# One attention and feed-forward layer on one core: P V and W_o taken whole in fp32 in the output's product

## The chip, the core and the metric

The kernel runs on one core of one Trainium2 chip. The metric is the device time of one execution in microseconds (us), the median of several runs. The core has a TensorE (PE; its weight loads are listed apart, as PEld), a VectorE (DVE), a ScalarE (ACT), a GpSimd (POOL) and a SyncE (SP) that here only issues DMAs. Each engine works through its own list of instructions in order, and semaphores order them against each other.

## The reference

Eight batches of 256 tokens, model width 128, 16 heads of 64, hidden width 512, everything in fp32:

```python
xn = layernorm(x)
h_in = layernorm(xn) * ln_w + ln_b
q, k, v = h_in @ W_q + b_q, h_in @ W_k + b_k, h_in @ W_v + b_v
pattern = softmax(where(causal, q k^T / 8, -inf))
z = pattern @ v
attn = einsum('bqhe,hed->bqd', z, W_o) + b_o
h = relu(xn @ quantize(W1)^T + b1)
ffn = h @ quantize(W2)^T + b2          # quantize gives -1, 0 or 1
out = x + attn + ffn
```

## The kernel before

**Split products.** A product in fp32r (a reduced fp32 that TensorE takes in one record of the trace) loses the low bits of its operands. So most products are made of parts: an operand `a` is kept as `a_hi` (rounded to fp32r) and `a_lo = a - a_hi`, and the product is `lo*hi + hi*lo + hi*hi`, three fp32r matmuls into one PSUM bank. The projections (`project`, L781 to L783) and V (`values`, L802 to L804) are made so from batch 1 on. Batch 0 has no parts of the weights yet and takes whole fp32 operands (L777, L798). Scores (L816) and P V (`heads`, L854 and L858) are whole fp32 throughout. A whole fp32 matmul of the code shows as two records in the trace.

**The output's product.** One PSUM bank per batch collects W2 h and W_o z, 128 x 256. Step `oa` (`first_output`) makes the eight matmuls of W2 (L912) and then those of head pairs 0 to 3 (L915 to L917, three per pair). Step `ob` (`last_output`, L924 to L926) makes pairs 4 to 7, and the last batch splits it into `ob` and `oc`. Its operands are `zT_hi`, copied by ACT from P V's bank (`copy_heads`, L497, one instruction of 128 x 512 for a duo of pairs), `zT_lo`, subtracted by DVE from the same bank (`low_heads`, L616), and `wo_hi` and `wo_lo`, made once by ACT (L547) and POOL (L459). The bank of P V is free for its next user when `zT_lo` is done (semaphore `z_lo`).

**The way of a head pair.** PE makes the scores (`s`), DVE adds the mask and takes the maximum (`m`, L597), ACT takes the exponential (`e`, L485, L487), DVE the inverse of the sums (`i`, L604), POOL multiplies (`p`, L308, L309), DVE turns 32 x 32 blocks (`t`, L610), SP issues four DMAs for two pairs that bring the blocks in place in `pT` (`d`, L345), and PE makes P V (`z`).

**The order.** Each engine follows a list written by hand: a HEAD for batches 0 and 1, a PLAN repeated for batches 2 to 6, and a TAIL for batch 7. A word is a step with its index; `+` and `-` name the next and the previous batch, and `:n` on PE is the bank. In the PLAN each engine mixes two batches: PE does z1, z2, z3, oa and ob of the batch before between the scores and projections of this one, and DVE does z1, z2 and z3 of the batch before and z0 of this one between the maxima.

Of the kernel before, what the change touches and what calls it, by code (L numbers as in the profile page):

```python
# [5 lines left out]
F32 = mybir.dt.float32  # L6
# [4 lines left out]
P = 128  # L11
# [43 lines left out]
PE_TAIL = ("pr4:2 s1 z1-:3 v0:0 s2 pr5:1 pr6:0 s3 z2-:2 s4 pr7:3 s5 z3-:1 oa-:0 f0:3 s6 s7 f1:1 v1:3 v2:2 v3:1 "  # L55
           "ob- z0:3 z1:2 tw6:1 tn3:0 tw7:3 z2:1 z3:0 oa:2 ob oc")
ACT_HEAD = ("wh0 wh1 pr0 pr1 wh2 wh3 xn e0 e1 pr2 e2 e3 pr3 aa e4 e5 pr4 e6 e7 pr5 pr6 e8 xh+ e9 f0 pr7 e10 e11 "
            "pr0+ e12 f1 e13 pr1+ e14 z0 xn+ e15 pr2+ oh e0+ e1+ pr3+ e2+ e3+ pr4+ z1 wh4 e4+ pr5+ e5+ e6+ pr6+ "
            "z2 e7+ f0+ wh5 z3 e8+")
ACT_PLAN = ("pr7- e9- e10- e11- xh f1- e12- e13- z0- pr0 e14- pr1 e15- xn pr2 e0 z1- e1 pr3 pr4 e2 e3 pr5 pr6 e4 "  # L60
            "e5 e6 e7 z2- z3- f0 e8")
ACT_TAIL = ("pr7- e9- e10- e11- xh f1- e12- e13- z0- pr0 e14- pr1 e15- pr2 xn e0 pr3 e1 z1- pr4 e2 e3 e4 e5 pr5 "
            "e6 e7 pr6 pr7 e8 z2- e9 z3- e10 e11 f0 f1 e12 e13 e14 e15 z0 w6 w7 z1 z2 z3")
DVE_HEAD = ("lz nh xb wl0 wl1 m0 m1 xn v0 m2 i0 m3 ln+ v1 i1 t0 m4 m5 m6 v2 th i2 m7 te0 m8 m9 i3 t1 v3 xh+ m10 "
# [3 lines left out]
DVE_PLAN = ("m1 xn z1- m2 t7- m3 v0 ln+ i0 i1 m4 v1 m5 t0 i2 m6 m7 t1 t2 z2- m8 z3- m9 m10 i3 v2 m11 o- i4 t3 xh+ "  # L68
            "m12 m13 v3 m14 i5 i6 m15 z0 t4 t5 m0+ i7 t6")
DVE_TAIL = ("m1 xn m2 t7- m3 i0 v0 m4 m5 z1- m6 i1 m7 i2 t0 m8 t1 m9 i3 m10 t2 m11 i4 t3 z2- i5 z3- t4 m12 t5 m13 "  # L70
            "m14 v1 i6 m15 v2 v3 i7 o- q7 z0 n3 z1 z2 z3 o")
POOL_HEAD = ("hs np wl2 wl3 p0 ln+ p1 p2 p3 xl+ p4 h0 p5 h1 p6 p7 ol p0+ p1+ wl4 ln++ wl5 p2+ p3+ h0+ xl++ p4+ p5+ "
             "p6+ p7+ h1+")
POOL_PLAN = ("p0 p1 p2 ln+ p3 xl+ p4 p5 p6 p7 h0 h1")
POOL_TAIL = ("p0 p1 p2 p3 p4 p5 h0 h1 p6")
# [44 lines left out]
def attention_ffn_kernel(nc, x, xT, w_q, w_k, w_v, w_o, w1T_in, w2T_in, columns, outT):  # L120
# [3 lines left out]
    with ctx:  # L124
# [15 lines left out]
        whi = {n: sb(f"w{n}_hi", [P, H * E], F32R) for n in "qkv"}  # L140
        wlo = {n: sb(f"w{n}_lo", [P, H * E], F32R) for n in "qkv"}
        wo = sb("wo", [P, PAIRS, D])
        wo_hi = sb("wo_hi", [P, PAIRS, D], F32R)
        wo_lo = sb("wo_lo", [P, PAIRS, D], F32R)
        w1T_raw = sb("w1T_raw", [D, FF])
        w2T_raw = sb("w2T_raw", [P, FC * D])
        w1T = sb("w1T", [D, FC, P], F32R)
# [25 lines left out]
        hT = sb("hT", [P, FC, S])  # L173
        hT_hi = sb("hT_hi", [P, FC, S], F32R)
        hT_lo = sb("hT_lo", [P, FC, S], F32R)
        zT_hi = sb("zT_hi", [P, PAIRS, S], F32R)
        zT_lo = sb("zT_lo", [P, PAIRS, S], F32R)
        xT_cur = sb("xT_cur", [D, 2, S])
        out_sb = sb("out_sb", [D, 2, S])
        scratch = out_sb[:, :, :].rearrange("d n s -> d (n s)")  # L180
# [35 lines left out]
        wo_hi_done = sem("wo_hi_done")  # L216
# [4 lines left out]
        z_hi = sem("z_hi")  # L221
        f_done = sem("f_done")
        xh_hi = sem("xh_hi")
        xn_hi = sem("xn_hi")
# [27 lines left out]
        wo_lo_done = sem("wo_lo_done")  # L252
        spread_done = sem("spread_done")
        rstd_done = sem("rstd_done")
        rstd_first = sem("rstd_first")
# [108 lines left out]
        def _(pool):  # L364
# [77 lines left out]
            for kind, index, b, _ in POOL_STEPS:  # L442
                if kind == "ln":
                    norms(b)
                elif kind == "hs":
                    first_heads_scale()
                elif kind == "np":
                    first_plain_norm()
                elif kind == "xl":
                    low_input(b)  # L450
                elif kind == "p":
                    divide(b, index)
                elif kind == "h":
                    hidden(b, index)
                elif kind == "wl":
                    low_part(nc.gpsimd.tensor_tensor, pool, index)
                else:
                    pool.wait_ge(wo_hi_done, 1)
                    nc.gpsimd.tensor_tensor(wo_lo[:, :, :], wo[:, :, :], wo_hi[:, :, :].bitcast(F32),  # L459
                                            ALU.subtract).then_inc(wo_lo_done, 1)  # L460

        @block.scalar
        def _(act):
# [30 lines left out]

            def copy_heads(b, duo):
                wait(act, z_psd, PAIRS // 2 * b + duo + 1)
                nc.scalar.activation(zT_hi[:, 2 * duo:2 * duo + 2, :], halves("z", duo, b), ACT.Copy).then_inc(z_hi, 1)  # L497

            def hidden(b, n):
                wait(act, f_psd, 2 * b + n + 1)  # L500
# [23 lines left out]
            for kind, index, b, _ in ACT_STEPS:  # L524
                if kind == "pr":
                    if (b, index) == (0, 0):
                        act.wait_ge(vec_in, 16)
                    project(b, index)
                elif kind == "e":
                    exponentials(b, index // 2, index % 2)  # L530
                elif kind == "z":
                    copy_heads(b, index)
                elif kind == "f":
                    hidden(b, index)
                elif kind == "xh":
                    heads_input(b)
                elif kind == "xn":
                    hidden_input(b)
                elif kind == "w":
                    copy_wide(index)  # L540
                elif kind == "wh":
                    high_part(index)
                elif kind == "aa":
                    prepare_ffn()
                else:
                    act.wait_ge(wo_in, 16)
                    nc.scalar.activation(wo_hi[:, :, :], wo[:, :, :], ACT.Copy).then_inc(wo_hi_done, 1)  # L547

        @block.vector
        def _(dve):  # L550
# [125 lines left out]
            for kind, index, b, _ in DVE_STEPS:  # L676
# [44 lines left out]
        def _(pe):  # L721
# [182 lines left out]
            def first_output(b):  # L904
                dst = bank("oa", 0, b)[:, 0:S]
                if b == 0:
                    pe.wait_ge(tern_ready, 2)
                    pe.wait_ge(wo_lo_done, 1)
                wait(pe, h_ready, 2 * b + 2)
                for hid in (hT_hi, hT_lo):  # L910
                    for c in range(FC):
                        nc.tensor.matmul(dst, w2T[:, c, :], hid[:, c, :], start=(hid is hT_hi and c == 0), stop=False)  # L912
                wait(pe, z_lo, PAIRS // 2 * b + 2)
                for p in range(PAIRS // 2):
                    nc.tensor.matmul(dst, wo_lo[:, p, :], zT_hi[:, p, :], start=False, stop=False)  # L915
                    nc.tensor.matmul(dst, wo_hi[:, p, :], zT_lo[:, p, :], start=False, stop=False)
                    nc.tensor.matmul(dst, wo_hi[:, p, :], zT_hi[:, p, :], start=False, stop=False)  # L917

            def last_output(b, duos):
                dst = bank("oa", 0, b)[:, 0:S]  # L920
                for p in range(2 * duos.start, 2 * duos.stop):
                    if p % 2 == 0:
                        wait(pe, z_lo, DUOS * b + p // 2 + 1)
                    nc.tensor.matmul(dst, wo_lo[:, p, :], zT_hi[:, p, :], start=False, stop=False)  # L924
                    nc.tensor.matmul(dst, wo_hi[:, p, :], zT_lo[:, p, :], start=False, stop=False)
                    last = nc.tensor.matmul(dst, wo_hi[:, p, :], zT_hi[:, p, :], start=False, stop=(p == PAIRS - 1))  # L926
# [98 lines left out]
```

## Time and profile before

| | us |
|---|---|
| median of 3 runs | 227.62 (227.01 to 228.51) |
| the profiled execution's own time | 227.57 |
| its span (first to last instruction) | 225.8 |

| engine | busy us | share of the span | instructions |
|---|---|---|---|
| PE | 216.5 | 96% | 2646 |
| PEld | 182.9 | 81% | 2646 |
| DVE | 201.5 | 89% | 776 |
| ACT | 195.4 | 87% | 733 |
| POOL | 184.8 | 82% | 363 |

The ends of matmuls are modelled and they are pipelined, so a duration of PE is not the time that a record takes from the next one; what a record costs in a stream is the distance from its start to the next start. The granted clock of TensorE is at full in all 40 slices of the page.

### The profile page before, as it was taken

Reading aid. Unit: us, or ns where it says so; the run is one execution under the profiler, and the core shown is the slowest. Engines: PE = TensorE matmul, PEld = TensorE weight load, DVE = VectorE, ACT = ScalarE, POOL = GpSimd, SP = SyncE. Lnnn points to the kernel's source line nnn. Section 1 sums busy time; section 2 is a strip of 40 time slices with the busy share of each in tenths; the row PEclk is TensorE's granted clock in tenths of the full one; section 3 lists DMA queues with packets and bytes.
Section 4 is the critical chain, followed back from the end, with each engine's and each line's share of the span. In section 5 each row is a group of like instructions: output and inputs, shape, how many; then the busy total and the mean of one; then the engine's idle time right before and its main releaser. Section 6 shows DMA issues by size and latency. Waiting matters only on the chain.

```text
span 225.8 us, 7611 instructions
## 1 busy us (share of the span) xinstructions
PE 216.5 (96%) x2646; PEld 182.9 (81%) x2646; DVE 201.5 (89%) x776; ACT 195.4 (87%) x733; POOL 184.8 (82%) x363
## 2 busy tenths in 40 slices
PE   7899799899999999999999998999999999999995
PEld 5667688788789888888889887988889889779874
DVE  3499979999999999989999999899999999999961
ACT  0899999987897999979998999979999799998850
POOL 5789999999967968997889978899789978987800
PEclk9999999999999999999999999999999999999999
DMA  5980576634667555735766465646756456848810
GB/s 155 300 247 3 116 167 141 140 66 126 142 139 142 119 117 137 154 104 149 165 142 142 104 131 133 144 103 142 172 127 169 73 137 134 180 105 192 207 41 23
DMA packets 24022, 30.66 MB, mean 136 GB/s; under 512 B 2608, under 2 KB 23088, under 8 KB 23984
## 3 DMA queue, kind: packets, MB, share of 16 engines
q1 hardware_dynamic: 23840, 30.16, 56.9%
q8 instruction: 21, 0.34, 0.6%
q14 instruction: 17, 0.14, 0.2%
q10 hardware_dynamic: 144, 0.02, 0.0%
HBM read 4.73 MB, written 1.05 MB: 26 GB/s over the span
## 4 chain that ended last, share of the span: by engine, by line
PE 41%; POOL 20%; ACT 15%; DVE 12%; DMA 6%; issue 2%; SPq 2%; POOLq 0%; DVEq 0%
PE s_ps L816 8%; PE m_ps L854 7%; POOL prob L309 5%; ACT prob L485 5%; DMA pT<-blocks 4%; POOL prob L308 4%; ACT prob L487 4%; DVE s_ps L597 4%; PE m_ps L781 4%; DVE blocks L610 4%; POOL xn_cur L388 3%; PE m_ps L858 3%; PE m_ps L782 3%; PE m_ps L783 3%; ACT qk L474 2%
## 5 line engine op out<-in xcount | busy, mean ns | idle before, releaser
L485 ACT ACTIVATE prob<-s_ps,neg_max 128x256 f32<-128x256 f32 x128 | 69.3, 541 | 10.5 <-DVE neg_max L597 10.3
L597 DVE CUSTOM_DVE_ANT_0 s_ps<-s_ps,causal 128x256 f32<-128x256 f32 x128 | 54.7, 427 | 8.3 <-PE s_ps L816 8.1
L309 POOL TENSOR_SCALAR prob<-prob,inv_sum 128x256 f32<-128x256 f32 x126 | 61.6, 489 | 0.0
L610 DVE STREAM_TRANSPOSE blocks<-prob 128x768 f32<-128x768 f32 x62 | 58.8, 962 | 0.8 <-POOL prob L309 0.3
L308 POOL TENSOR_SCALAR prob<-prob,inv_sum 128x128 f32<-128x128 f32 x126 | 48.1, 382 | 13.4 <-DVE inv_sum L604 13.3
L487 ACT ACTIVATE prob<-s_ps,neg_max 128x128 f32<-128x128 f32 x128 | 55.4, 433 | 0.0
L816 PE MATMUL s_ps<-qk 64*64 64x64 f32 (+2 forms) x1280 | 46.7, 278 | 0.8 <-ACT prob L487 0.7
L816 PEld LDWEIGHTS s_ps<-qk 64*64 64x64 f32 x1280 | 39.1, 132 | 9.7 <-issue 4.7
L854 PE MATMUL m_ps<-pT,v 128*64 128x256 f32 x256 | 40.0, 388 | 2.5 <-DMA pT<-blocks 2.5
L597 DVE CUSTOM_DVE_ANT_0 s_ps<-s_ps,causal_first 128x128 f32<-128x128 f32 x128 | 42.3, 331 | 0.0
L474 ACT ACTIVATE qk<-m_ps,vecs 128x256 f32<-128x256 f32 x64 | 34.9, 546 | 2.0 <-PE m_ps L783 1.6
L597 DVE DVE_READ_ACCUMULATOR2_ANT neg_max<- 128x1 f32 x256 | 36.1, 141 | 0.0
L476 ACT ACTIVATE qk<-m_ps,vecs 128x256 f32<-128x256 f32 x64 | 35.3, 553 | 0.0
L487 ACT ACTIVATION_READ_ACCUMULATOR prob<-s_ps,neg_max 128x1 f32 x128 | 34.6, 270 | 0.0
L485 ACT ACTIVATION_READ_ACCUMULATOR prob<-s_ps,neg_max 128x1 f32 x128 | 33.7, 263 | 0.0
L858 PEld LDWEIGHTS m_ps<-pT,v 128*64 128x64 f32 x256 | 19.1, 137 | 8.5
L858 PE MATMUL m_ps<-pT,v 128*64 128x128 f32 x256 | 25.2, 273 | 0.0
L616 DVE TENSOR_TENSOR zT_lo<-m_ps,zT_hi 128x512 fp32r<-128x512 f32 x32 | 21.9, 686 | 2.7 <-ACT zT_hi L497 2.4
L497 ACT ACTIVATE zT_hi<-m_ps 128x512 fp32r<-128x512 f32 x32 | 20.7, 647 | 3.6 <-PE m_ps L858 3.5
L622 DVE COPY v<-m_ps 128x512 f32<-128x512 f32 x32 | 21.6, 678 | 0.3 <-PE m_ps L804 0.3
L439 POOL TENSOR_TENSOR hT_lo<-hT,hT_hi 128x512 fp32r<-128x512 f32 x16 | 20.7, 1291 | 1.3
L854 PEld LDWEIGHTS m_ps<-pT,v 128*64 128x64 f32 x256 | 15.1, 136 | 5.4 <-issue 3.3
(122 smaller groups left out, 524.4 us busy)
## 6 DMA issues: line engine op xcount, KB each, us to landing
pT<-blocks SPq DMA_DIRECT2D x124, 192.0 KB, 3.6
xT_cur<-in_xT SPq DMA_DIRECT2D x8, 128.0 KB, 2.2
outT<-out_sb SPq DMA_DIRECT2D x8, 128.0 KB, 1.7
x_all<-in_x SPq DMA_DIRECT2D x1, 768.0 KB, 8.5
wv_raw<-in_w_v SPq DMA_DIRECT2D x2, 256.0 KB, 5.4
wo<-in_w_o SPq DMA_DIRECT2D x1, 512.0 KB, 6.5
x_all<-in_x SPq DMA_DIRECT2D x2, 128.0 KB, 3.8
wq_raw<-in_w_q SPq DMA_DIRECT2D x2, 128.0 KB, 2.7
```

The lines of the kernel that those rows point to most:

```text
L308: op(first, first, inv_sum[:, j, 2 + h:3 + h], 0.0, ALU.mult, ALU.add)
L309: last = op(later, later, inv_sum[:, j, h:h + 1], 0.0, ALU.mult, ALU.add)
L474: nc.scalar.activation(qk[:, j, 0, :], halves("pr", pair, b)[:, 0, :], ACT.Identity, bias=vecs[:, BQ + pair:BQ + pair + 1])
L476: last = nc.scalar.activation(qk[:, j, 1, :].rearrange("e (g j k) -> e g j k", g=TILES, j=QT), halves("pr", pair, b)[:, 1, :].rearrange("e ...
L485: nc.scalar.activation(later, s_ps[:, pair % 2, h, 0:S].rearrange("p (g j k) -> p g j k", g=TILES, j=QT), ACT.Exp, bias=neg_max[:, j, h:h ...
L487: nc.scalar.activation(first, s_ps[:, pair % 2, h, S:W].rearrange("p (j k) -> p j k", j=QT), ACT.Exp, bias=neg_max[:, j, 2 + h:3 + h], sca ...
L597: last = nc.vector.tensor_tensor_reduce(out=sc, in0=sc, in1=mask, scale=-SCALE, scalar=-MASKED, op0=ALU.add, op1=ALU.min, accum_out=neg_ma ...
L610: nc.vector.transpose(blocks[:, duo, :, n, :, :], prob[:, pair % NBUF, :, :, :, :] .rearrange("p h j g k -> p (j g) h k")).then_inc(turned, 1)
L616: nc.vector.tensor_tensor(zT_lo[:, both, :], halves("z", duo, b), zT_hi[:, both, :].bitcast(F32), ALU.subtract).then_inc(z_lo, 1)
L816: return nc.tensor.matmul(at[side * E:side * E + E], qk[rows, j, 0, places], keys[rows], start=True, stop=True)
L854: nc.tensor.matmul(dst[h * E:h * E + E, n, :], v[:, 0, cols], turned_parts(n, h)[0], start=True, stop=False)
L858: last = nc.tensor.matmul(dst[h * E:h * E + E, n, P:S], v[:, 1, cols], turned_parts(n, h)[1], start=False, stop=True)
```

## The change

`zT_hi` and `zT_lo` become one fp32 tile `zT`, written by the same ACT copy (its semaphore is now `z_done`). `low_heads` and its 32 instructions on DVE go. `wo_hi` and `wo_lo` and the two instructions that make them go. PE multiplies whole `wo` by whole `zT` in fp32, one matmul of the code for a pair where there were three. PE's waits on `z_lo` become waits on `z_done`. The lists of ACT and POOL lose one word each (`oh`, `ol`), those of DVE all words `z`; PE's and SP's lists stay as they are.

```diff
-DVE_PLAN = ("m1 xn z1- m2 t7- m3 v0 ln+ i0 i1 m4 v1 m5 t0 i2 m6 m7 t1 t2 z2- m8 z3- m9 m10 i3 v2 m11 o- i4 t3 xh+ "
+DVE_PLAN = ("m1 xn m2 t7- m3 v0 ln+ i0 i1 m4 v1 m5 t0 i2 m6 m7 t1 t2 m8 m9 m10 i3 v2 m11 o- i4 t3 xh+ m12 m13 v3 "
...
-        zT_hi = sb("zT_hi", [P, PAIRS, S], F32R)
-        zT_lo = sb("zT_lo", [P, PAIRS, S], F32R)
+        zT = sb("zT", [P, PAIRS, S])
...
-                nc.scalar.activation(zT_hi[:, 2 * duo:2 * duo + 2, :], halves("z", duo, b), ACT.Copy).then_inc(z_hi, 1)
+                nc.scalar.activation(zT[:, 2 * duo:2 * duo + 2, :], halves("z", duo, b), ACT.Copy).then_inc(z_done, 1)
...
-                    pool.wait_ge(wo_hi_done, 1)
-                    nc.gpsimd.tensor_tensor(wo_lo[:, :, :], wo[:, :, :], wo_hi[:, :, :].bitcast(F32),
-                                            ALU.subtract).then_inc(wo_lo_done, 1)
...
-                    act.wait_ge(wo_in, 16)
-                    nc.scalar.activation(wo_hi[:, :, :], wo[:, :, :], ACT.Copy).then_inc(wo_hi_done, 1)
...
-            def low_heads(b, duo):
-                wait(dve, z_hi, PAIRS // 2 * b + duo + 1)
-                both = slice(2 * duo, 2 * duo + 2)
-                nc.vector.tensor_tensor(zT_lo[:, both, :], halves("z", duo, b), zT_hi[:, both, :].bitcast(F32),
-                                        ALU.subtract).then_inc(z_lo, 1)
...
             def first_output(b):
                 if b == 0:
                     pe.wait_ge(tern_ready, 2)
-                    pe.wait_ge(wo_lo_done, 1)
+                    pe.wait_ge(wo_in, 16)
...
-                wait(pe, z_lo, PAIRS // 2 * b + 2)
+                wait(pe, z_done, PAIRS // 2 * b + 2)
                 for p in range(PAIRS // 2):
-                    nc.tensor.matmul(dst, wo_lo[:, p, :], zT_hi[:, p, :], start=False, stop=False)
-                    nc.tensor.matmul(dst, wo_hi[:, p, :], zT_lo[:, p, :], start=False, stop=False)
-                    nc.tensor.matmul(dst, wo_hi[:, p, :], zT_hi[:, p, :], start=False, stop=False)
+                    nc.tensor.matmul(dst, wo[:, p, :], zT[:, p, :], start=False, stop=False)
```

`last_output` changes in the same way.

On PE, in HEAD, PLAN and TAIL alike, step `oa` stood as follows between the scores and the hidden product (w2T is the feed-forward's weight):

```order
L912 MATMUL m_ps<-hT_hi,w2T 128x256 x4
L912 MATMUL m_ps<-hT_lo,w2T 128x256 x4
L915 MATMUL m_ps<-zT_hi,wo_lo 128x256
L916 MATMUL m_ps<-zT_lo,wo_hi 128x256
L917 MATMUL m_ps<-zT_hi,wo_hi 128x256
```

The last three rows come four times, once for a pair. Now the same place reads:

```order
L891 MATMUL m_ps<-hT_hi,w2T 128x256 x4
L891 MATMUL m_ps<-hT_lo,w2T 128x256 x4
L894 MATMUL m_ps<-zT,wo 128x256 x4
L879 MATMUL m_ps<-xnT_lo,w1T 128x256
L880 MATMUL m_ps<-xnT_hi,w1T 128x256
```

Twelve fp32r matmuls became four whole fp32 ones; what stands ahead and behind is the same, and so it is for `ob`.

On DVE, near the head of the PLAN, the low part of the previous batch's duo 1 stood between the hidden input's low part and the maximum of head 2:

```order
L673 TENSOR_TENSOR xnT_lo<-m_ps,xnT_hi 128x256 [waits xn_hi]
L616 TENSOR_TENSOR zT_lo<-m_ps,zT_hi 128x512 [waits z_hi]
L597 ISA s_ps,neg_max<-s_ps,causal 128x256 [waits s_in_psum]
L597 ISA neg_max 128x1
L597 ISA s_ps,neg_max<-s_ps,causal_first 128x128
```

After the change:

```order
L654 TENSOR_TENSOR xnT_lo<-m_ps,xnT_hi 128x256 [waits xn_hi]
L584 ISA s_ps,neg_max<-s_ps,causal 128x256 [waits s_in_psum]
L584 ISA neg_max 128x1
L584 ISA s_ps,neg_max<-s_ps,causal_first 128x128
L584 ISA neg_max 128x1
```

Nothing else moved: DVE's list is the old one with the 32 rows L616 taken out, and what followed each of them comes directly.

## Rows read from the trace of the kernel before

**Rows 1.** The page: span, and part 1, busy time of each engine.

```profile
span 225.8 us, 7611 instructions
PE 216.5 (96%) x2646; PEld 182.9 (81%) x2646; DVE 201.5 (89%) x776; ACT 195.4 (87%) x733; POOL 184.8 (82%) x363
```

**Rows 2.** Timeline of PE (start, length, operation): step `oa` of batches 0, 3, 5.

```profile
43.35 0.62 PE L912 MATMUL m_ps<-hT_hi,w2T 128*128 128x256 f32 x4
...
120.57 0.74 PE L912 MATMUL m_ps<-hT_hi,w2T 128*128 128x256 f32 x4
...
172.35 0.72 PE L912 MATMUL m_ps<-hT_hi,w2T 128*128 128x256 f32 x4
```

**Rows 3.** Timeline of PE: twelve W_o matmuls of `oa`, first, and what follows.

```profile
121.62 0.28 PE L915 MATMUL m_ps<-zT_hi,wo_lo 128*128 128x256 f32 x1
...
123.03 0.28 PE L900 MATMUL m_ps<-xnT_lo,w1T 128*128 128x256 f32 x1
```

**Rows 4.** Timeline of PE: twelve W_o matmuls of `ob`, first, and what follows.

```profile
103.62 0.28 PE L924 MATMUL m_ps<-zT_hi,wo_lo 128*128 128x256 f32 x1
...
105.00 0.43 PE L802 MATMUL m_ps<-wv_hi,x2T_lo 128*128 128x512 f32 x1
```

**Rows 5.** Timeline of PE: whole fp32 products of batch 0, two records each.

```profile
11.85 0.59 PE L777 MATMUL m_ps<-x2T,wq_raw 128*128 128x256 f32 x2
12.28 0.59 PE L777 MATMUL m_ps<-x2T,wk_raw 128*128 128x256 f32 x2
```

**Rows 6.** Timeline of PE: fp32r matmuls right behind whole fp32 ones (L889).

```profile
28.96 0.36 PE L900 MATMUL m_ps<-xnT_lo,w1T 128*128 128x256 f32 x1
29.16 0.28 PE L901 MATMUL m_ps<-xnT_hi,w1T 128*128 128x256 f32 x1
29.28 0.28 PE L900 MATMUL m_ps<-xnT_lo,w1T 128*128 128x256 f32 x1
```

**Rows 7.** Waits, 60 to 190 us: who waited for whom, us, times, longest.

```profile
PE m_ps L854 <- DMA pT<-blocks: 1.8, 3, 1.0
...
PEld s_ps L816 <- ACT qk L476: 0.3, 2, 0.2
...
PEld m_ps L945 <- ACT qk L476: 0.3, 1, 0.3
PEld m_ps L781 <- ACT qk L476: 0.2, 1, 0.2
```

**Rows 8.** Windows, 60 to 190 us: busy of PE, PEld, DVE, ACT, POOL; clock.

```profile
60.00:190.00 130.00, 128.19 (x1656) 111.49 (x1658) 123.59 (x479) 118.90 (x457) 109.82 (x222) 1.00 0.59 133
```

**Rows 9.** Timeline of PE: P V of duo 1 in three batches, idle before.

```profile
62.44 0.65 PE L854 MATMUL m_ps<-pT,v 128*64 128x256 f32 x4 [0.56 <-DMA pT<-blocks]
113.45 0.65 PE L854 MATMUL m_ps<-pT,v 128*64 128x256 f32 x4 [0.22 <-DMA pT<-blocks]
139.72 0.65 PE L854 MATMUL m_ps<-pT,v 128*64 128x256 f32 x4 [0.98 <-DMA pT<-blocks]
```

**Rows 10.** The chain that ended last: the landing ahead of 139.72.

```profile
134.58 5.00 DMA pT<-blocks
```

**Rows 11.** Groups by line and form: what the change takes away.

```profile
L616 DVE TENSOR_TENSOR zT_lo<-m_ps,zT_hi 128x512 fp32r<-128x512 f32 x32 | 21.9, 686 | 2.7 <-ACT zT_hi L497 2.4
L547 ACT ACTIVATE wo_hi<-wo 128x1024 fp32r<-128x1024 f32 x1 | 1.1, 1056 | 0.0
L459 POOL TENSOR_TENSOR wo_lo<-wo,wo_hi 128x1024 fp32r<-128x1024 f32 x1 | 2.4, 2372 | 0.0
```

**Rows 12.** Timeline of PE: short halts before 60 us and in the tail.

```profile
58.30 0.38 PE L781 MATMUL m_ps<-x2T_hi,wq_lo 128*128 128x256 f32 x1
...
60.03 0.44 PE L945 MATMUL m_ps<-ident,xn_cur 128*128 128x128 f32 x2
...
197.04 0.78 PE L816 MATMUL s_ps<-qk 64*64 64x256 f32 x20 [0.19 <-ACT prob L487]
...
215.15 0.63 PE L880 MATMUL m_ps<-ident,prob 128*128 128x128 f32 x4 [0.21 <-DVE prob L629]
```

More of the change, by code:

```diff
@@ L57 @@
 ACT_HEAD = ("wh0 wh1 pr0 pr1 wh2 wh3 xn e0 e1 pr2 e2 e3 pr3 aa e4 e5 pr4 e6 e7 pr5 pr6 e8 xh+ e9 f0 pr7 e10 e11 "
-            "pr0+ e12 f1 e13 pr1+ e14 z0 xn+ e15 pr2+ oh e0+ e1+ pr3+ e2+ e3+ pr4+ z1 wh4 e4+ pr5+ e5+ e6+ pr6+ "
-            "z2 e7+ f0+ wh5 z3 e8+")
+            "pr0+ e12 f1 e13 pr1+ e14 z0 xn+ e15 pr2+ e0+ e1+ pr3+ e2+ e3+ pr4+ z1 wh4 e4+ pr5+ e5+ e6+ pr6+ z2 "
+            "e7+ f0+ wh5 z3 e8+")
 ACT_PLAN = ("pr7- e9- e10- e11- xh f1- e12- e13- z0- pr0 e14- pr1 e15- xn pr2 e0 z1- e1 pr3 pr4 e2 e3 pr5 pr6 e4 "
@@ L64 @@
 DVE_HEAD = ("lz nh xb wl0 wl1 m0 m1 xn v0 m2 i0 m3 ln+ v1 i1 t0 m4 m5 m6 v2 th i2 m7 te0 m8 m9 i3 t1 v3 xh+ m10 "
[3 rows of a table removed]
-DVE_PLAN = ("m1 xn z1- m2 t7- m3 v0 ln+ i0 i1 m4 v1 m5 t0 i2 m6 m7 t1 t2 z2- m8 z3- m9 m10 i3 v2 m11 o- i4 t3 xh+ "
[L69 to L72, printed above, removed]
+            "i4 t2 m11 t3 m12 m13 i5 t4 m14 bo m15 i6 t5 m0+ xn+ m1+ i7 t6 m2+ m3+ t7 i0+ te1 m4+ i1+ m5+ m6+ "
+            "ln++ i2+ t0+ m7+ t1+ m8+ m9+ i3+ v0+ m10+ v1+ m11+ o i4+ t2+ t3+ v2+ xh++ m12+ m13+ i5+ v3+ m14+ "
+            "m15+ i6+ t4+ t5+ m0++ t6+ i7+")
+DVE_PLAN = ("m1 xn m2 t7- m3 v0 ln+ i0 i1 m4 v1 m5 t0 i2 m6 m7 t1 t2 m8 m9 m10 i3 v2 m11 o- i4 t3 xh+ m12 m13 v3 "
+            "m14 i5 i6 m15 t4 t5 m0+ i7 t6")
+DVE_TAIL = ("m1 xn m2 t7- m3 i0 v0 m4 m5 m6 i1 m7 i2 t0 m8 t1 m9 i3 m10 t2 m11 i4 t3 i5 t4 m12 t5 m13 m14 v1 i6 "
+            "m15 v2 v3 i7 o- q7 n3 o")
+POOL_HEAD = ("hs np wl2 wl3 p0 ln+ p1 p2 p3 xl+ p4 h0 p5 h1 p6 p7 p0+ p1+ wl4 ln++ wl5 p2+ p3+ h0+ xl++ p4+ p5+ "
              "p6+ p7+ h1+")
@@ L142, in attention_ffn_kernel @@
         wo = sb("wo", [P, PAIRS, D])
-        wo_hi = sb("wo_hi", [P, PAIRS, D], F32R)
-        wo_lo = sb("wo_lo", [P, PAIRS, D], F32R)
         w1T_raw = sb("w1T_raw", [D, FF])
@@ L215, in attention_ffn_kernel @@
         w_hi_done = [sem(f"w_hi_done{n}") for n in range(len(SPLITS))]
-        wo_hi_done = sem("wo_hi_done")
         act_chain = sem("act_chain")
@@ L220, in attention_ffn_kernel @@
         exp_done = sem("exp_done")
-        z_hi = sem("z_hi")
         f_done = sem("f_done")
@@ L240, in attention_ffn_kernel @@
         last_narrow = sem("last_narrow")
-        z_lo = sem("z_lo")
+        z_done = sem("z_done")
         v_done = sem("v_done")
@@ L251, in attention_ffn_kernel @@
         w_lo_done = [sem(f"w_lo_done{n}") for n in range(len(SPLITS))]
-        wo_lo_done = sem("wo_lo_done")
         spread_done = sem("spread_done")
@@ L454, in _ @@
                     hidden(b, index)
-                elif kind == "wl":
+                else:
                     low_part(nc.gpsimd.tensor_tensor, pool, index)
-                else:
-                    pool.wait_ge(wo_hi_done, 1)
-                    nc.gpsimd.tensor_tensor(wo_lo[:, :, :], wo[:, :, :], wo_hi[:, :, :].bitcast(F32),
-                                            ALU.subtract).then_inc(wo_lo_done, 1)
         @block.scalar
@@ L542, in _ @@
                     high_part(index)
-                elif kind == "aa":
+                else:
                     prepare_ffn()
-                else:
-                    act.wait_ge(wo_in, 16)
-                    nc.scalar.activation(wo_hi[:, :, :], wo[:, :, :], ACT.Copy).then_inc(wo_hi_done, 1)
         @block.vector
@@ L682, in _ @@
                     turn_blocks(b, index)
-                elif kind == "z":
-                    low_heads(b, index)
                 elif kind == "v":
@@ L741, in wait_taken @@
                 elif kind == "z":
-                    wait(pe, z_lo, PAIRS // 2 * b + index + 1)
+                    wait(pe, z_done, PAIRS // 2 * b + index + 1)
                 elif kind == "tw":
@@ L922, in last_output @@
                     if p % 2 == 0:
[L923 to L926, printed above, removed]
+                        wait(pe, z_done, DUOS * b + p // 2 + 1)
+                    last = nc.tensor.matmul(dst, wo[:, p, :], zT[:, p, :], start=False, stop=(p == PAIRS - 1))
                 if duos.stop == DUOS:
```

3 rows, old and new, of the table DVE_HEAD are left out of this document.

## The prediction

> **What bounds the kernel now.** I read the page's busy shares first. PE stands at 96% and DVE at 89% of the span [rows 1], so the eye falls on these two, and the change moves work from the second to the first. A busy share of PE is no proof, because durations of pipelined matmuls overlap. So next I read PE's timeline by starts. From step oa of batch 0 at 43.35 to that of batch 5 at 172.35 there are five periods in 129.0 us, 25.8 each, and the stretch between the first and the third of these rows holds no long hole [rows 2]. Then I read the waits of 60 to 190 us. PE waited there 1.8 us for DMAs, in three places, and its weight loads 0.8 us for ACT's evictions [rows 7]; the three places are P V of duo 1, with 0.56, 0.22 and 0.98 us [rows 9]. That is 2.6 us of 130. Without them a period is about 25.8 - 2.6/5 = 25.3 us, all of it streaming on PE. DVE is busy 123.6 of these 130 us, ACT 118.9, POOL 109.8 [rows 8]. So in the steady part PE sets the pace, and DVE, close behind it, decides only the short waits. The clock is granted in full there (1.00 in [rows 8]), which is the upper of the two levels, 2.4 GHz.
>
> **The change, part by part.**
>
> PE's own work. Twelve fp32r matmuls of oa go from 121.62 to the next product's start at 123.03, 1.41 us, 0.118 each [rows 3]. Twelve of ob go from 103.62 to 105.00, 1.38 us, 0.115 each [rows 4]. Together 2.79 us a batch. In their place come eight whole fp32 products of the same shape. The same shape and type stands in batch 0: two records, and the next product starts 12.28 - 11.85 = 0.43 us later [rows 5]. Eight of them are 3.44 us. So PE has 3.44 - 2.79 = 0.65 us more a batch, over eight batches **+5.2 us**. Three records are replaced by two, but each of the two takes 0.215.
>
> The Trainium skill speaks to this step. FP8 and Floating Point Precision, section TensorE Precision Notes, says that a true FP32 product takes four passes through the array, where the reduced one truncates its operand and so takes one. By that rule four passes replace three and 2.79 us would become 3.72, a loss of 0.93 a batch or 7.4 in all. By the rows it is 5.2, since an fp32r record at this width takes 0.115 to 0.118 where half a record of whole fp32 takes 0.108. The trace is used.
>
> The switch of types. A whole fp32 product now stands between fp32r ones twice a batch, in oa and ob, for batches 0 to 6: 14 returns to fp32r. Where this happens before (behind L889), the first fp32r record lasts 29.16 - 28.96 = 0.20 us against 0.12 for the next [rows 6], 0.08 more. But L889 moves only 64 columns, so its stream is too short to cover the next weight load. A product of 256 columns gives it 0.215 us of cover. I take 0, and keep 14 x 0.08 = 1.1 us as the upper bound; below nothing I see no reason, as the next load can do no better than be hidden.
>
> DVE's 32 subtractions go, 0.686 us each, 21.9 us in all [rows 11]. None is worth its length: DVE is not what ends PE's waits, except through the chain of a head pair. That chain is the one that counts for P V of duo 1: maxima, exponentials, POOL's multiplication, DVE's turning, and a DMA that landed 5.00 us after it began [rows 10]. Between the maxima of heads 1 and 2 DVE now saves one subtraction, so the landing comes up to 0.69 earlier, while PE comes there 0.65 later by its own work. 0.69 + 0.65 = 1.34 is more than the longest of the three waits, 0.98 [rows 9], so all three should close: **-1.8 us**. Of the 0.8 us for ACT's evictions I expect the same [rows 7], since ACT's work a batch does not grow while PE's does: **-0.8**.
>
> The rest. POOL's `wo_lo` (2.37 us) and ACT's `wo_hi` (1.06) stood in the HEAD, at 35 to 40 us [rows 11]. Nothing on PE waits for them themselves, but POOL's multiplications of batch 1 stand behind the first. Between 58.30 and 60.03 PE made two projections, twelve fp32r records, in 1.73 us where 12 x 0.115 is 1.38: 0.35 us of halts that these two reliefs and DVE's should close, **-0.35**. In the tail PE waited 0.19 for an exponential and 0.21 for DVE's last multiplication [rows 12]; DVE has lost several subtractions ahead of the second, and PE arrives later at both: **-0.4**. The ACT copy into one fp32 tile keeps its shape and I cost it at nothing. The last batch's twelve plus twelve matmuls stand at the very end, after everything else has finished, and their 0.65 us is in the sum in full.
>
> Sum: 5.2 - 1.8 - 0.8 - 0.35 - 0.4 = +1.85 us. The profiled execution took 227.57 us by its own time, with a span of 225.8, and the median of the runs is 227.62, so both give **229.5 us**, 0.8% slower.
>
> For the bounds of this case: if only the DMA waits close, the gain is 1.8 and the time 231.0. If further short halts of PE that these views don't list close as well, one more microsecond or so at most (a period of 25.8 holds 2.6/5 = 0.5 by the rows, and I allow 0.2 beyond), the time is 228.5.
>
> **The rivals.**
>
> *The price in full.* PE's 5.2 us come on top and no wait closes, because the waits on DMAs move along with PE. For it speaks that the chain of duo 1 itself starts at PE's scores. Against it: the extra PE work lies between those scores and P V, and DVE's part got shorter. 227.6 + 5.2 = 232.8 us.
>
> *The switch costs.* As forecast, but each of the 14 returns to fp32r costs its 0.08 [rows 6]: 229.5 + 1.1 = 230.6 us.
>
> *Nothing is left.* All of the 5.2 is absorbed in PE's halts, more than I count. It needs 1.85 us of halts that the waits view shows only in part. 227.6 us.
>
> *Cheaper whole fp32, the other side.* If a whole fp32 record streamed at the pace of an fp32r one, 16 records of 0.118 would be 1.89 us for 2.79, and PE would save 0.9 a batch, 7.2 in eight. Half of that would be held by the DMA waits of [rows 9], since the other engines' work in a period is nearly as long (DVE 123.6 of 130 before, [rows 8]): 224.0 us. It decides from a record below 2.79/16 = 0.174 us. Against it stand the records of [rows 5], at 0.215 in this very kernel with the clock granted in full.
>
> The Trainium skill has a rule that would make it come true: TensorE: Matmul & The Clock Gate, section Back-to-back issue gap, gives the gap of one matmul by its columns alone, 109 ns for 256, whatever the type. By that figure 16 records would be 1.75 us. The trace does not agree for whole fp32 (0.215 us), and that is why this rival gets little.
>
> **How the numbers follow.** Forecast 0.72, price in full 0.07, switch costs 0.08, nothing left 0.08, cheaper fp32 0.05. A difference of 1%, 2.3 us, is about what a measurement of this kernel can tell from no change; it lies at 229.9, close above the forecast. I count 0.28 of the forecast's 0.72 above that line, and with the price in full and the switch costs slower is 0.28 + 0.07 + 0.08 = 0.43. Within 1% is 0.44 of the forecast and 0.08, 0.52. Faster is 0.05. The range is 228.3 to 232.0: below lie the cheaper fp32 and nearly all of nothing left, above half of the price in full.
>
> **What would show it.** In the profile after, the two W_o stretches should be four products of 1.72 us each, starts 0.215 apart; PE's DMA waits from 60 to 190 us should be under 0.5; five periods of oa, batch 0 to batch 5, should take 129.0 + 3.3 - 2.6 - 0.35 = 129.3, about 25.9 each. PE's instructions fall by 64 x 3 - 128 = 64. DVE's busy time should fall by about 22 us and its idle time rise by more. The prediction is wrong if a record takes other than 0.21 to 0.22, if the first fp32r record behind wo is longer than its neighbours, or if the waits for pT stay or a new wait of PE on ACT or POOL appears.

## The result, and the profile after

| | before | after |
|---|---|---|
| median of the runs beside each other, us | 227.7 | 231.19 (230.43 to 231.78) |
| ratio, 95% interval | | 1.0133 [1.0091, 1.0176] |
| the profiled execution's own time, us | 227.57 | 230.43 |

The kernel became slower by 1.3%, where 0.8% was forecast (229.5 us); 231.19 lies in the range of 228.3 to 232.0. A second measurement of the same kernel on another chip gave 230.92 us and 1.0137 [1.0107, 1.0167] (below), so the gap to the forecast is real: 3.0 to 3.1 us came by the two ratios, where 1.85 was forecast.

The page of after, its span and busy times, which answer to [rows 1]:

```profile
span 228.6 us, 7449 instructions
PE 221.2 (97%) x2582; PEld 183.9 (80%) x2582; DVE 184.3 (81%) x744; ACT 195.2 (85%) x732; POOL 182.1 (80%) x362
```

PE has 64 records fewer and is busy 4.7 us longer. DVE is busy 17.2 us less, not 22 as the prediction said; the 21.9 us of subtractions are gone, and its other instructions were busy longer. ACT and POOL keep their work but for the copy and the subtraction of `wo`.

PE's timeline of after at step `oa` (start, length, operation), with what follows it, which answers to [rows 3]:

```profile
122.80 1.89 PE L894 MATMUL m_ps<-zT,wo 128*128 128x256 f32 x8
124.33 0.47 PE L879 MATMUL m_ps<-xnT_lo,w1T 128*128 128x256 f32 x1
124.64 0.28 PE L880 MATMUL m_ps<-xnT_hi,w1T 128*128 128x256 f32 x1
124.76 0.28 PE L879 MATMUL m_ps<-xnT_lo,w1T 128*128 128x256 f32 x1
```

The same place before, whose first and 13th record stand in [rows 3]; the 14th is needed here:

```profile
123.15 0.28 PE L901 MATMUL m_ps<-xnT_hi,w1T 128*128 128x256 f32 x1
```

Single starts of the eight records are 0.215 us apart. The first fp32r record behind them is listed as starting inside the last of them, so the stretch is best read to the second, at L880. Before it took 123.15 - 121.62 = 1.53 us, after 124.64 - 122.80 = 1.84, so this `oa` costs 0.31 more. `ob` of before starts at the 103.62 of [rows 4], and the second record behind it is

```profile
105.26 0.39 PE L803 MATMUL m_ps<-wv_lo,x2T_hi 128*128 128x512 f32 x1
```

An `ob` of after, where L782 is the same record:

```profile
130.62 1.89 PE L901 MATMUL m_ps<-zT,wo 128*128 128x256 f32 x8
132.15 0.58 PE L781 MATMUL m_ps<-wv_hi,x2T_lo 128*128 128x512 f32 x1
132.57 0.40 PE L782 MATMUL m_ps<-wv_lo,x2T_hi 128*128 128x512 f32 x1
```

That is 1.64 us before and 1.95 after, again 0.31 more. There are 15 stretches of W_o. Each against its own of before and read in this way, 14 cost 0.29 to 0.38 us more, and the double one at the end costs 0.63. They differ because the twelve fp32r records take 1.36 us at some places and up to 1.41 at others, while the eight whole ones take 1.72 everywhere. Added up, PE's own work grew by **5.2 us**, as forecast; the 4.6 us in two expectations below is one `oa` and one `ob` taken eight times. (Some 0.06 us of each `ob` in batches 1 to 5 comes back at the transposing records right behind V, which take 0.18 us before and 0.14 after; this is a short halt that closed.) The step `oa` of batches 0 and 5 of after, which answer to [rows 2]:

```profile
43.04 0.62 PE L891 MATMUL m_ps<-hT_hi,w2T 128*128 128x256 f32 x4
...
173.79 0.73 PE L891 MATMUL m_ps<-hT_hi,w2T 128*128 128x256 f32 x4
```

Five periods take 130.75 us, where 129.0 stood before and 129.3 was forecast. P V of duo 1 at the places of the first and the third of [rows 9] (idle before it in brackets):

```profile
62.66 0.65 PE L833 MATMUL m_ps<-pT,v 128*64 128x256 f32 x4 [0.50 <-DMA pT<-blocks]
...
140.41 0.65 PE L833 MATMUL m_ps<-pT,v 128*64 128x256 f32 x4
```

The halt of 0.98 us is gone and that of 0.56 stayed at 0.50. The waits of 60 to 190 us (who waited for whom, us in total, times, longest), which answer to [rows 7]:

```profile
DVE s_ps L584 <- PE s_ps L795: 10.7, 13, 1.5
...
PE m_ps L833 <- DMA pT<-blocks: 0.7, 2, 0.5
PEld s_ps L795 <- ACT qk L466: 0.5, 3, 0.2
PEld m_ps L760 <- ACT qk L466: 0.5, 3, 0.2
PEld m_ps L920 <- ACT qk L466: 0.2, 1, 0.2
```

PE's waits for DMAs fell from 1.8 to 0.7 us. Those of its weight loads for ACT's evictions rose from 0.8 to 1.2, where they should have closed. DVE waited 10.7 us for PE's scores; the same view of before has

```profile
DVE s_ps L597 <- PE s_ps L816: 3.9, 12, 0.6
```

So most of what DVE was relieved of became idle time in front of PE. The busy times of the same stretch (PE, PEld, DVE, ACT, POOL, clock, as in [rows 8]):

```profile
60.00:190.00 130.00, 129.25 (x1597) 110.31 (x1596) 112.24 (x456) 117.24 (x451) 107.97 (x218) 1.00 0.57 132
```

In the tail, the places of [rows 12]:

```profile
199.08 0.78 PE L795 MATMUL s_ps<-qk 64*64 64x256 f32 x20 [0.22 <-ACT prob L477]
```

```profile
217.51 0.27 PE L859 MATMUL m_ps<-ident,prob 128*128 128x128 f32 x1
```

The wait for the exponential stayed, the one for DVE's multiplication closed.

**Where the difference went**, by the start of the same step in both profiled executions (after less before). In batch 0, `oa` is 0.31 us early. At the scores of batches 3, 4 and 5 PE is 0.74, 1.24 and 1.75 late, 0.5 a batch. At duo 1 of batch 4 it falls back to 0.69, since the halt of 0.98 there is gone, and rises again to 2.76 at duo 1 of batch 7. Duo 2 of that batch gives 0.5 back, and the end is 2.86 late. So 5.2 us came and 2.3 went: 0.3 in the head, 1.0 at one P V, 0.5 in the tail, and the rest, net, in steps of 0.25 or less. The 0.3 of the head need not come from the edit. The kernels below with two products, with the price only and with four products have the work of before up to this `oa`, and reach it 0.94, 0.56 and 0.12 us early. One profiled execution differs from another by that much there.

### The profile page after: what moved, and what is told of

It reads as the page before. It is cut to its first block, busy times and chain, and to the rows that moved or that the text cites. A ratio compares the mean times of both kernels' runs of the same rounds, so it can differ in the third digit from the quotient of the medians.

```text
span 228.6 us, 7449 instructions
## 1 busy us (share of the span) xinstructions
PE 221.2 (97%) x2582; PEld 183.9 (80%) x2582; DVE 184.3 (81%) x744; ACT 195.2 (85%) x732; POOL 182.1 (80%) x362
## 4 chain that ended last, share of the span: by engine, by line
PE 72%; ACT 12%; DMA 6%; DVE 4%; SPq 2%; issue 2%; DVEq 0%; ACTq 0%
PE s_ps L795 13%; PE m_ps L833 11%; DMA pT<-blocks 6%; PE m_ps L894 6%; PE m_ps L901 5%; PE m_ps L760 5%; PE m_ps L837 5%; PE m_ps L891 4%; PE m_ps L762 4%; PE m_ps L761 4%; ACT prob L475 4%; ACT prob L477 3%; PE m_ps L781 3%; PE m_ps L783 2%; PE m_ps L782 2%; SPq L339 2%
## 5 line engine op out<-in xcount | busy, mean ns | idle before, releaser
L837 PEld LDWEIGHTS m_ps<-pT,v 128*64 128x64 f32 x256 | 18.7, 137 | 8.9
L487 ACT ACTIVATE zT<-m_ps 128x512 f32<-128x512 f32 x32 | 20.6, 643 | 6.1 <-PE m_ps L837 5.9
L760 PE MATMUL m_ps<-x2T_hi,wq_lo 128*128 128x256 f32 x56 | 18.2, 324 | 0.6 <-issue 0.6
L833 PEld LDWEIGHTS m_ps<-pT,v 128*64 128x64 f32 x256 | 15.0, 136 | 4.4 <-issue 1.4
```

Of the source, the lines that this page charges most:

```text
L760: nc.tensor.matmul(dst, wlo[kind][:, cols], x2T_hi[:, :], start=True, stop=False)
L833: nc.tensor.matmul(dst[h * E:h * E + E, n, :], v[:, 0, cols], turned_parts(n, h)[0], start=True, stop=False)
L837: last = nc.tensor.matmul(dst[h * E:h * E + E, n, P:S], v[:, 1, cols], turned_parts(n, h)[1], start=False, stop=True)
```

## The experiments

Three theories were to be told apart. **Relief**: DVE's shorter chain lands `pT` earlier and so pays for part of PE's price, as predicted. **Lateness**: PE coming later to the same landing closes the halts, whatever DVE does. **Chance**: what a halt is at one place depends on how slowly that execution's last DMA landed, so that another execution of the same kernel would have other halts. Ratios are to the kernel before on the same chip; us are ratios times 227.6.

### The changed kernel again

No edit.

> The changed kernel once more, beside the runs below on the same chip. Both theories: ratio to before 1.011 to 1.015, since nothing differs; its first four times lay in two groups, 230.5 and 231.8 us, and more runs tell whether they come again. PE's own price in the profile is 0.58 us a batch (oa and ob with the step behind each), 4.6 us in eight.

Measured 230.92 us, 1.0137 [1.0107, 1.0167]. Its profile is a second execution of the same kernel, on another chip, and speaks against chance in the steady part. PE waits 0.7 us for DMAs from 60 to 190 us, as in the first one, and nearly all of it at the P V that had 0.50 there:

```profile
63.50 0.44 PE L833 MATMUL m_ps<-pT,v 128*64 128x256 f32 x2 [0.74 <-DMA pT<-blocks]
```

Ten of the 124 transfers of `pT` take over 4.5 us from issue to landing in each of the two, and nine of the ten are the same ones. The median difference of one transfer between the two executions is 0.07 us.

### DVE's subtractions kept, unread

The changed kernel with the DVE lists of before. The result goes to a tile that nobody reads, and the bank is freed by it, as before.

```diff
+                nc.vector.tensor_tensor(zT_lo[:, both, :], halves("z", duo, b), zT[:, both, :],
+                                        ALU.subtract).then_inc(z_lo, 1)
...
-                    wait(pe, z_done, PAIRS // 2 * b + index + 1)
+                    wait(pe, z_lo, PAIRS // 2 * b + index + 1)
```

> The changed kernel with DVE's 32 subtractions put back where they stood; their result is read by nobody, and a bank of P V is free only when its subtraction is done, as before. Theory A (PE sets the pace and pays in full, and what comes back comes from DVE's shorter chain, above all at P V of duo 1 of batch 4, where 1.04 us came back): 1.0 to 1.6 us slower than the changed kernel, ratio to before 1.018 to 1.020, with the DMA waits of PE back. Theory B (what came back came from PE being later, not from DVE): the same as the changed kernel, 1.013.

Measured 231.42 us, 1.0153 [1.0116, 1.0190]. Duo 1 of batch 4, PE's timeline of this run:

```profile
140.24 0.39 PE L805 MATMUL s_ps<-qk 64*64 64x128 f32 x8
140.56 0.44 PE L843 MATMUL m_ps<-pT,v 128*64 128x256 f32 x2
```

The halt is closed here too, with all the subtractions back on DVE. PE's waits for DMAs from 60 to 190 us are 0.6, one place. So the relief isn't needed for it. This kernel and the changed one can't be told apart by their ratios.

### Relief only

The kernel before without the subtractions; the matmul that took the low part of P V takes the high part again, so PE has the same records. The output counts the product of the high parts twice and leaves the low part of P V out; the kernel is only good for its time.

```diff
-                    nc.tensor.matmul(dst, wo_hi[:, p, :], zT_lo[:, p, :], start=False, stop=False)
+                    nc.tensor.matmul(dst, wo_hi[:, p, :], zT_hi[:, p, :], start=False, stop=False)
...
-                    wait(pe, z_lo, PAIRS // 2 * b + index + 1)
+                    wait(pe, z_hi, PAIRS // 2 * b + index + 1)
```

> The kernel before, with all twelve fp32r matmuls of W_o in each of oa and ob, but without DVE's subtractions: the matmuls that took the low part of P V take its high part again, so the low part of P V is left out of the output. It is DVE's relief alone. Theory A: PE's three waits for pT (1.8 us) close for the most part, 1.2 to 2.0 us faster, ratio 0.991 to 0.995. Theory B: no change, 0.999 to 1.001. If DVE were the bound after all: up to 32 x 0.6 = 19 us faster.

Measured 227.34 us, 0.9984 [0.9962, 1.0005]: at most 0.9 us, and about 0.4. The waits of 60 to 190 us and duo 1 of batch 4 in this run's timeline:

```profile
DVE s_ps L597 <- PE s_ps L816: 9.3, 15, 1.2
...
PE m_ps L854 <- DMA pT<-blocks: 1.6, 3, 0.8
```

```profile
139.31 0.44 PE L854 MATMUL m_ps<-pT,v 128*64 128x256 f32 x2 [0.81 <-DMA pT<-blocks]
```

Three waits stay, and 1.6 of the 1.8 us. This settles against relief by itself as the closer of these waits: 21.9 us less on an engine that was busy 89% of the span bought 0.4, and the interval allows none.

### Only duo 1's subtraction kept

The changed kernel, with the eight subtractions of duo 1 back, one a batch (`z1-` in DVE's PLAN, between the maxima of heads 1 and 2), and the wait for them.

```diff
-DVE_PLAN = ("m1 xn m2 t7- m3 v0 ln+ ...
+DVE_PLAN = ("m1 xn z1- m2 t7- m3 v0 ln+ ...
...
+                    if index == 1:
+                        wait(pe, z_lo, b + 1)
```

> The changed kernel with only the eight subtractions of duo 1 put back on DVE, which stand ahead of the maxima and inverses that open POOL's next run. Theory A: they are the ones that count, so as slow as with all 32 put back, 1.0 us or more over the changed kernel (ratio 1.017 to 1.020). If it is DVE's load as a whole: a quarter of that, 0.3 us over the changed kernel. Theory B: no difference.

Measured 231.48 us, 1.0155 [1.0125, 1.0185]. It can't be told from the changed kernel (1.0137) nor from all four kept (1.0153). The prediction's term of 1.8 us named this one instruction; by the two ratios it is worth 0.4 us, and the intervals allow none.

### The price only

The kernel before with all that ACT, POOL and DVE do; only PE's W_o matmuls are the new ones, and they wait for what they waited for.

```diff
-                    nc.tensor.matmul(dst, wo_lo[:, p, :], zT_hi[:, p, :], start=False, stop=False)
-                    nc.tensor.matmul(dst, wo_hi[:, p, :], zT_lo[:, p, :], start=False, stop=False)
-                    nc.tensor.matmul(dst, wo_hi[:, p, :], zT_hi[:, p, :], start=False, stop=False)
+                    nc.tensor.matmul(dst, wo[:, p, :], zT[:, p, :], start=False, stop=False)
```

> The kernel before with nothing changed but PE: whole fp32 W_o times whole fp32 P V, while ACT and POOL still make wo_hi and wo_lo, DVE still makes the 32 low parts, and PE waits for them as before. It is PE's price alone, with no relief anywhere. The first four runs gave 1.0137 for the change and 1.0153 with DVE's work kept, whose intervals overlap. Theory A (a PE that is later closes some of its own halts; relief of the others gives back 0.5 us at most): ratio 1.014 to 1.018, 3.2 to 4.1 us of a gross 4.6. Theory B (the reliefs gave back the 1.5 us between gross 4.6 and net 3.1): 1.020 or more.

Measured 231.41 us, 1.0152 [1.0120, 1.0185]: +3.5 us for 5.2 of work (its 15 stretches add up to the same as in the changed kernel). So 1.7 us is absorbed without any relief. This run's waits of 60 to 190 us:

```profile
PE m_ps L854 <- DMA pT<-blocks: 1.8, 3, 0.7
```

The total is what it was before, though PE comes later. The three P V behind it, from the timeline, as in [rows 9]:

```profile
62.46 0.65 PE L854 MATMUL m_ps<-pT,v 128*64 128x256 f32 x4 [0.55 <-DMA pT<-blocks]
```

```profile
114.89 0.65 PE L854 MATMUL m_ps<-pT,v 128*64 128x256 f32 x4 [0.59 <-DMA pT<-blocks]
```

```profile
153.54 0.65 PE L854 MATMUL m_ps<-pT,v 128*64 128x256 f32 x4 [0.71 <-DMA pT<-blocks]
```

The 0.98 near 140 us is closed here too, the 0.22 at 113.45 has become 0.59, and the third halt stands at a later duo, where none was before.

### Four products, two products

Two steps of the same lever with DVE's work kept: the kernel before with `wo_hi` times `zT_lo` added a second time, and the kernel before without `wo_lo` times `zT_hi`. Each is 64 records of 0.115 us, 7.4 us more or less on PE.

```diff
 # four products, in oa and in ob
+                    nc.tensor.matmul(dst, wo_hi[:, p, :], zT_lo[:, p, :], start=False, stop=False)
 # two products, in oa and in ob
-                    nc.tensor.matmul(dst, wo_lo[:, p, :], zT_hi[:, p, :], start=False, stop=False)
```

> The kernel before with one more fp32r matmul for each pair: the product of the high part of W_o and the low part of P V is added twice, so that term counts double in the output. PE has 64 records of 0.115 us more, 7.4 us in all, and no other engine has less or more to do. Theory A: the same 1.0 to 1.5 us of halts close as in the change, so 5.9 to 6.4 us slower, ratio 1.026 to 1.028. If every microsecond of PE is paid: 1.032. If PE were not the bound: under 1.010.

> The kernel before without the product of the low part of W_o and the high part of P V, which is left out of the output: 64 records of 0.115 us less on PE, 7.4 us. Theory A: an earlier PE opens halts at P V of duo 1 and at evictions, since DVE (123.6 of 130 us busy), ACT and POOL are nearly as long; 3 to 5 us faster, ratio 0.978 to 0.987. If PE alone sets the time: 7.4 us faster, 0.967.

Measured: four 232.75 us, 1.0219 [1.0190, 1.0249], +5.0 us; two 225.83 us, 0.9914 [0.9889, 0.9939], -2.0. The way up costs two thirds of the work, the way down returns a quarter of it. Both lie outside what I had expected: I took the same 1.0 to 1.5 us of closing halts for the way up, and 3 to 5 us of gain for the way down. Two products' waits of 60 to 190 us show what came up in PE's place:

```profile
PEld m_ps L802 <- DVE v L622: 2.2, 5, 0.4
PE m_ps L854 <- DMA pT<-blocks: 2.1, 4, 1.1
```

The first, once a batch, is a wait for DVE's eviction of V, which the same view of before doesn't have.

### One product, without and with DVE's subtractions

The changed kernel with the product in fp32r: ACT's copy writes `zT` as fp32r and `wo_hi` is made again. The low parts of W_o and of P V are left out. PE has 128 records fewer than before, 14.7 us. The second kernel adds the unread subtractions of the first experiment.

```diff
-        zT = sb("zT", [P, PAIRS, S])
+        zT = sb("zT", [P, PAIRS, S], F32R)
...
-                    nc.tensor.matmul(dst, wo[:, p, :], zT[:, p, :], start=False, stop=False)
+                    nc.tensor.matmul(dst, wo_hi[:, p, :], zT[:, p, :], start=False, stop=False)
```

> The changed kernel with W_o and P V rounded to fp32r and one fp32r matmul a pair; the low parts of both are left out of the output. PE has 64 x 2 records of 0.115 us less than before, 14.7 us, and DVE its subtractions less. It shows where the next bound lies once PE is relieved. Theory A: ACT and POOL, busy 118.9 and 109.8 of 130 us, hold it at about a period of 24.3 us for 25.8, so 8 to 11 us faster than before, ratio 0.952 to 0.965. If only PE counts: 0.935.

> The kernel with one fp32r matmul a pair (low parts of W_o and P V left out of the output, 0.985 of before), with DVE's 32 subtractions put back; nobody reads their result, but they hold the banks of P V as before. With the whole fp32 product the same 32 subtractions made a difference of 0.2% at most (1.0137 and 1.0153). Theory A (PE hid them): here PE has 2.8 - 0.9 = 1.9 us a batch less and can't hide them, so they cost 1.5 to 4 us, ratio 0.992 to 1.000. Theory C (DVE's load never matters in this kernel, the rest is latency): the same as without them, 0.985.

Measured 224.37 us, 0.9851 [0.9814, 0.9887] without and 225.91, 0.9915 [0.9888, 0.9943] with. The first was expected at 0.952 to 0.965, so relieving PE is worth far less than I thought. Windows and waits of 60 to 190 us of one product without them:

```profile
60.00:190.00 130.00, 121.22 (x1585) 102.96 (x1583) 112.06 (x456) 117.91 (x456) 108.67 (x222) 1.00 0.58 133
```

```profile
DVE blocks L602 <- POOL prob L305: 6.7, 10, 1.4
...
PE m_ps L838 <- DMA pT<-blocks: 3.9, 6, 1.2
PEld m_ps L838 <- DVE x2T L654: 3.8, 5, 1.0
PE m_ps L838 <- DVE x2T L654: 3.0, 5, 0.8
```

And with them:

```profile
PE m_ps L848 <- DMA pT<-blocks: 5.4, 7, 1.3
PEld m_ps L796 <- DVE v L616: 4.7, 5, 1.2
...
PE m_ps L796 <- DVE v L616: 3.7, 5, 0.9
```

Here the subtractions cost 1.5 us, where beside whole fp32 they cost 0.4 or nothing. With them, the step from two products to one gives nothing (0.9914 and 0.9915): PE no longer sets the pace. Where PE now waits longest is V's eviction by DVE and the landings behind DVE's turning; that these two decide the time is read from the waits, and the next experiment shows how little such a reading can be worth.

### One product, other banks

The last halts of one product, on `x2T`, stood at the P V of duo 0. I took its PSUM bank for the cause and exchanged it with that of the next projection.

```diff
-           "f1:2 s6 s7 z0:0 pr0+:1 pr1+:2 pr2+:3 pr3+:1 xn+:0 s0+")
+           "f1:2 s6 s7 z0:1 pr0+:0 pr1+:2 pr2+:3 pr3+:1 xn+:0 s0+")
```

> The kernel with one fp32r matmul a pair (low parts of W_o and P V left out of the output), with two PSUM banks exchanged in PE's PLAN: P V of duo 0 takes bank 1 and the next batch's first projection bank 0. In the former, PE halted 0.4 to 0.9 us a batch before P V of duo 0, for DVE to read the transposed input out of bank 0; the projection has to wait for that input anyway. Theory A: these halts go, 4.0 us over six batches, of which half or so comes back elsewhere: 1 to 3 us faster than with one product alone, ratio 0.972 to 0.981. If the halts only move to the projection behind: 0.985.

Measured 224.12 us, 0.9858 [0.9818, 0.9898], the same as without the exchange. The waits of 60 to 190 us:

```profile
PE m_ps L838 <- DMA pT<-blocks: 4.0, 4, 1.4
...
PEld m_ps L838 <- ACT qk L468: 1.5, 2, 0.9
```

I had expected 1 to 3 us. The halt on `x2T` is gone and the time is where it was: the halt was slack of PE, not its cost (the intervals leave room for some 1 us). Both one-product kernels beat before and after. They are faster because they leave the low parts out, and are no replacement where those are wanted.

## Why the prediction was right or wrong

The kernels by PE's work and DVE's (us against before, PE's from starts of records, time from the ratios):

| kernel | subtractions | PE's work | time |
|---|---|---|---|
| four products | kept | +7.4 | +5.0 |
| price only | kept | +5.2 | +3.5 |
| changed kernel, subtractions kept | kept | +5.2 | +3.5 |
| before | kept | 0 | 0 |
| two products | kept | -7.4 | -2.0 |
| one product, subtractions kept | kept | -14.7 | -1.9 |
| changed kernel (both measurements) | gone | +5.2 | +3.0 to +3.1 |
| relief only | gone | 0 | -0.4 |
| one product | gone | -14.7 | -3.4 |

**What bounds the kernel: right.** PE sets the pace, and the table says by how thin a margin. Work added to it costs two thirds of its length (67 and 68%). Work taken away returns 27% over the first 7.4 us, and nothing over the next 7.4 while DVE keeps its list. The busy shares of 96 and 89% in [rows 1] didn't tell this; the wait of DVE for PE's scores (3.9 us before, 10.7 after) and the single edits did.

**PE's own work: right.** A record of whole fp32 takes 0.215 us, as [rows 5] said, eight of them behind each other start 0.215 apart, and 5.2 us came. The Trainium skill, FP8 and Floating Point Precision, section TensorE Precision Notes, says four passes for true FP32. The kernel that in fact makes four fp32r products has 7.4 us of work and takes 1.0219 against the 1.0152 of the whole product, so a whole fp32 product is cheaper here than four single ones.

**The switch of types at nothing: right.** From the start of the last whole record (124.31) to the start of the second fp32r record behind it (124.64) are 0.33 us, which is 0.215 for the whole record and 0.117 for the first fp32r one. No 0.08 is in it, so the rival of 1.1 us falls. The 0.47 us of the first record's listed length is a modelled end, no cost.

**DVE's relief pays for the DMA waits, -1.8: this is the step that failed.** The prediction added 0.69 (DVE's instruction) and 0.65 (PE's lateness) and compared 1.34 with the longest wait of 0.98. Three things were wrong in it.

First, the relief doesn't shorten the chain. The prediction named one subtraction, 0.69 us. In DVE's PLAN three stand ahead of the turning that completes duo 1 (`z1-`, `z2-` and `z3-` ahead of `t3`), 2.06 us by their length, and not even these come back. From the scores of heads 0 and 1 to the end of duo 1's turning batch 4 took 20.12 us before, 20.28 after and 19.96 with relief only. The start of that chain is tied to PE's scores, and DVE, relieved, waits for them (10.7 and 9.3 us). Relief only leaves 1.6 of the 1.8 us, and a kernel with all the subtractions kept loses the 0.98 as well.

Second, the 0.98 isn't a lateness of the chain that some engine could make up. It stands where the last of four DMAs landed late. Those four of duo 1 in batch 4 (issued from 132.6, 132.3 and 134.0 us on), from issue to landing (shortest, median, longest), in the kernel before, with relief only, and after:

```profile
DMA to landing us min/median/max: 3.2/3.8/5.0
```

```profile
DMA to landing us min/median/max: 3.2/3.8/4.9
```

```profile
DMA to landing us min/median/max: 3.1/3.7/3.9
```

The 0.98 of [rows 9] was a landing of 5.0 us [rows 10]. The same transfer takes 3.5 to 4.0 us in every kernel in which PE does more or less work than before, with and without the subtractions, and even where PE comes 1 us earlier and doesn't halt there (two products, issued from 131.7 us on):

```profile
DMA to landing us min/median/max: 3.2/3.5/4.0
```

So lateness, too, is only half of it: coming later helped because the slow landing went to another transfer, and coming earlier did the same. Over the whole run the figures are 3.0/3.6/5.4 before and 3.0/3.6/5.6 after. The Trainium skill, SBUF — State Buffer, section The DMA setup-cost knee, gives a fixed 2 us and bytes over 436 GB/s, an estimate of 2.4 us for 192 KB. The trace's shortest is 3.0 and its longest 5.4. In each kernel 6 to 12 of the 124 transfers take over 4.5 us, nearly always the last of a duo's four, and which ones they are changes with the timing of the lists. It hardly changes between two executions of one kernel.

Third, I took the halts of one schedule as what the kernel always has and closed them all. Closed waits open elsewhere: in price only they add up to 1.8 us again, at other places. What PE's added work alone absorbs is 1.7 us of 5.2 (price only), with the relief 2.1. That stands against the 3.35 us of the prediction's returns together.

**ACT's evictions, -0.8: wrong.** They are 1.2 us after, and 0.9 in its second execution. The reason given, that ACT's work stays while PE's grows, doesn't touch a wait of some 0.2 us that comes right behind the projection that ACT evicts; its distance on PE is unchanged (this is argued from the order, no run tried it).

**The head, -0.35: about half.** From 58.30 to 60.03 were 1.73 us [rows 12]. After, the same twelve records take 60.30 - 58.75 = 1.55, so 0.18 of the 0.35 closed; price only, which has no relief, takes 60.05 - 58.49 = 1.56 and relief only 60.03 - 58.46 = 1.57. Either edit closes it, so the relief of ACT and POOL can't be named as its cause.

**The tail, -0.4: reached, by one of its two waits.** The wait for DVE's multiplication (0.21) closed with some more, 0.5 us, while the wait for the exponential stayed (0.22). DVE's relief isn't the cause: price only, which has none, gets back the same 0.5 between `ob` of batch 6 and W_o of batch 7 (3.72 us late at the one, 4.01 behind it, 3.50 at the other).

**The sum.** 5.2 came and 2.1 was returned, 3.1 us left, between the 1.85 of the forecast and the 5.2 of the price in full. Neither mechanism is the right one: DVE's relief earns some 0.4 us, against the forecast, and yet a third of the price is absorbed by PE alone, against the rival, which had the waits move along and nothing close. The direction held because PE's price was sized well; the range held because its upper end, 232.0, was set close below that rival's 232.8. The 231.0 us that the bounds give if only the DMA waits close is nearest to the number, but by luck, since 1.1 of those 1.8 us closed and other halts closed with them. Of the rivals, nothing left and cheaper fp32 are refuted, the second by the 0.215 us of every record. The rule behind it, the Trainium skill's TensorE: Matmul & The Clock Gate, section Back-to-back issue gap, with 109 ns for 256 columns, agrees within 10% with fp32r records (0.115 to 0.118) and not with whole fp32 ones.

**What stays open.** Why a landing takes 5 us at one duo and 3.7 at another, and what in the timing moves the slow one, wasn't tried. Nor was it settled whether relief is worth 0.4 us beside whole fp32 or nothing, as both intervals hold zero.

## What to carry to other kernels

Cost a changed product from the starts of records of its own type and width: 5.2 us were forecast from three such readings, and 5.2 came. When you measure it afterwards, take every place and not one, as the same twelve fp32r records took 1.36 us at some places and 1.41 at others. Give nothing back for an engine that is relieved unless that engine's own waits show that it is the one waited for: look first at how long it waits for the bound engine itself. A halt behind a slow DMA landing is no reserve that other work can fill: at the place of the longest halt every change of PE's work, up or down, moved the slow landing to another transfer. The price alone got back 1.7 us of the 3.35 hoped for. Test relief and price by a kernel each.

## What the runs showed of the hardware that was not expected

- A whole fp32 matmul of 256 columns is two records of 0.215 us, 0.43 in all, against 0.35 for three fp32r ones at 0.117. Returning to fp32r costs nothing.
- The landing of a 192 KB transfer of the same kind ranges from 3.0 to 5.4 us inside one execution, with the clock granted in full; the median stayed at 3.6 in all six kernels read for it. The spread isn't chance: two executions of one kernel on two chips have nine of their ten landings over 4.5 us at the same transfers.
- An engine busy 89% of the span, relieved of 21.9 us, gave 0.16% [-0.05, 0.38]; the same relief gave 0.65% when PE had 14.7 us less to do.
